# Trainium2, FFT mixer and convolution experts on eight cores: set-up pieces of the first image moved, both group means one product later, a stencil half moved into the last norm chain

## The chip, the cores and the metric

One Trainium2 chip; the program runs on 8 of its cores (two dies, cores 0 to 3 and 4 to 7). Every core has TensorE (PE, matmuls into PSUM banks; its weight loads are shown as PEld), VectorE (DVE), ScalarE (ACT), GpSimd (POOL) and SyncE (SP), which issues the transfers. Each engine runs its own queue in order, and the engines meet only at semaphores. The metric is the device time of the slowest core, in microseconds (us).

## The reference

Two blocks, each behind a group norm over 32 groups, are added to x (16 images of 32 x 32 pixels, 384 channels):

```python
x = x + L0(gn(x))
x = x + L1(gn(x))

# L0
h = einsum('bhwc,cm->bhwm', x, w_pw1)                  # 384 -> 768
h = star_scale * maximum(h, 0) ** 2 + star_bias;  bias = h
f = rfft2(h, axes=(1, 2), norm='ortho')                # 8 blocks of 96 channels
o1r = relu(xr @ w1[0] - xi @ w1[1] + b1[0]);  o1i = relu(xi @ w1[0] + xr @ w1[1] + b1[1])
o2r = softshrink(o1r @ w2[0] - o1i @ w2[1] + b2[0]);  o2i = softshrink(o1i @ w2[0] + o1r @ w2[1] + b2[1])
y = irfft2(o2r + 1j * o2i, s=(H, W)) + bias
return einsum('bhwm,mc->bhwc', y, w_pw2)               # 768 -> 384

# L1
xc = conv1(x)                                          # 384 -> 16, 1 x 1
h = mean(xc) @ H_w.T + H_b;  g = softmax over the two largest of 4 gates
experts: for f in 1, 2, 4, 8: down(convl(up(xc, f)))   # bilinear up, 3 x 3, bilinear down
out = sum(Es * reshape(g, (E, B, 1, 1, 1)))            # gates of other images too
return conv2(out)                                      # 16 -> 384
```

The reshape of g takes the gates in another order than the experts' images, so a core needs the gates of four images to finish its own two.

## The kernel before, in words

Each core runs six images one after the other (NI = 6): four whose gates it needs, then its own two. The last of them (image 5, the second own image) has nothing behind it, so its end is the end of the kernel. The order of work is written by hand, one queue per engine (`@block.tensor`, `@block.scalar`, `@block.vector`, `@block.gpsimd`, `@block.sync`), with semaphores between them; nothing plans it.

**One image.** The first pointwise product runs over 16 tiles, 0 to 15: two channel halves of 384 by eight tiles of 128 tokens (`pw1`, nine matmuls per tile, L599 to L601; the first half of the first image goes by thirds through eight banks). ScalarE takes the relu (L981), ScalarE or GpSimd the square. VectorE's `fold_rows` makes sums and differences of two tiles (L1143, L1145), always for an odd tile and the one ahead of it. Then come twelve *fold products* on TensorE (`transform`, eight matmuls each, L628), called g0 to g11 in the texts below: the Fourier transform along one axis, folded. ScalarE copies half of each result (L1001), VectorE does the additions of the fold (L1153, L1155), and the fold is finished on VectorE for even ones (`fold_even`) and on GpSimd for odd ones. A fold product waits until the fold before it has been taken out of the banks:

```python
pe.wait_ge(hid_ready, NT * b + RT * (m + 1))
ge(pe, fold_sb, 4 * HT * b + 2 * tile + parity)
```

g0 to g5 need the first channel half only, and in the first image stand behind tiles 10 to 15; g6 to g11 need tiles 8 to 15 folded by `fold_rows`, and stand beside the units of the spectral network. In all later images g0 to g5 stand two tiles earlier (behind tiles 8 to 13). The names of the rows for this: `hid` is the hidden image, `mix` the fold's buffers, `spec` the spectrum.

The spectral network follows in eight units u: first layer (`layer1_x`, `layer1_y`, L648, L658), relu on ScalarE (`hidden`), an upper and a lower part of the result for exact products, second layer (`layer2_x`, `layer2_y`, L678 to L691), the softshrink on VectorE (`shrunk`, L1178, L1182). Its lower parts are subtracted on GpSimd (L1615; and L1622 for the input of the second pointwise product). Then the second pointwise product (`pw2`, groups of three matmuls called `pw2_part`, L711 to L713), transfers that regroup rows and columns, and the inverse transforms, which run beside the tiles of the next image.

**Set-up in the first image.** `signed_weights` on ScalarE (called behind tile 13, `n == NT + 5`) makes the negative copies of the first-layer weights w1 (L1065) and of the second-layer weights w2x, w2y (L1066, L1067), and then the upper parts of the two latter (L1069, L1070). TensorE waits for all three signs (`setup_act` at 3) ahead of the first unit. On VectorE `stencils_out` (four products, L1419, and one sum, L1422) stands ahead of tile 8's slot, and `layer2_biases` (five small instructions, L1379 to L1383, and the lower parts of the second-layer weights, L1386, two of them) stands behind the last `fold_rows` of the image, in unit 0 and ahead of g6's fold. `setup_act`, `w2_hi_sb`, `w2_sb` are the semaphores of these.

**The change of image.** In `pw2` of each image but the last, TensorE also makes the two group means of the norm of the next image (`group_mean`, L583, two small matmuls): the first averages the means, then VectorE's chain `within` (L1239 to L1245: a sum, a difference, a square, a sum) makes what the second averages, `variance` (L1249) and a root on GpSimd follow. Both stand behind a row of three `pw2_part`, the first behind row HT, the second behind row HT + 1, so that nine matmuls stand between them.

**The end.** Behind the last inverse transform VectorE adds the residual (L1215), takes the statistics (L1220, L1234) and runs the norm chain of the last image; `scaled_conv1` (L1272) scales the conv1 weights by it. TensorE makes the first half of the first own image's stencil, the two means, `mean_through` (six small matmuls for a bias, L846), `conv1` of the second own image in two halves (12 matmuls, L838), and after that the second half of the first own image's stencil (`stencil(0, 1)`, five products over one bank, L863, NV = 5). ScalarE and VectorE shift conv1's result into the taps (`shifted`, L1047 and L1050; `unshifted`, L1361), the stencils of the second own image read those, `expert_out` (ScalarE) and `expert_lo` (VectorE) take a finished stencil half out, and twelve output products (`conv2`, L874) with twelve additions (`output`, L1374) end it, three for each half of each own image (KC = 3). Each addition is followed by a transfer of 256 KB (L574).

The two queues around the end, before (TensorE, then VectorE):

```python
mean_through(1, front_bank[1]); conv1(1, 0); conv1(1, 1); stencil(0, 1)
for n in range(0, KC): conv2(n)
...
expert_lo(0, 0); unshifted(1, 0); unshifted(1, 1); expert_lo(0, 1)
for n in range(KC): output(n)
```

## Time and profile before

| what | value |
| --- | --- |
| time, median of 3 runs | 808.47 us (807.98 to 809.03) |
| the profiled execution's own time | 805.82 us |
| spans of cores 0 to 7 in it | 803.9, 803.6, 802.1, 803.7, 802.7, 801.9, 802.9, 802.9 us |
| mean granted clock of the cores | 0.990 to 0.996 |
| TensorE matmul / weight load busy | 761.9 us (95%) / 651.4 us (81%) |
| VectorE busy | 579.5 us (72%) |
| ScalarE / GpSimd busy | 332.8 us (41%) / 347.6 us (43%) |
| HBM read / written | 32.25 / 11.01 MB |

The profile is of one execution; its own time stands between the median and the spans, and a sum that is made from its rows is made against that time. Busy shares are means over the whole span. A row of a timeline names an engine, a line of the kernel, an operation, the result and its operands by name, sizes as partitions x elements, and how many instructions of that line ran in a row (x4); what stands in brackets behind it is the time for which the engine had nothing to do ahead of it, and what it waited for. PEclk is the clock that TensorE was granted, 1.00 being 2.4 GHz and 0.50 being 1.2 GHz. A chain of waits goes back from the last instruction, at each step to what released it:

```profile
PE 72%; DVE 14%; issue 6%; DMA 3%; ACT 2%; SPq 1%; POOL 1%; DVEq 0%; POOLq 0%; ACTq 0%
```

### The profile page before, as it was taken

To read this page: it belongs to the slowest core of one execution; us is meant where nothing else is said; L and a number is where in the kernel's file an instruction comes from. 1 tells how busy PE (TensorE), PEld (TensorE's weight loads), DVE (VectorE), ACT (ScalarE), POOL (GpSimd) and SP (SyncE) were. 2 spreads that over 40 slices of the span, in tenths; PEclk is the share of its full clock that TensorE was granted. 3 is DMA by queue.
4 is the path that set the end of the run, shared out by engine and by line. 5 is a ranking of instruction groups with operands and counts; after the bars stand their busy time and mean duration, and the time that the engine had idled before them with its cause. 6 is when DMAs were issued, how large, how long until landed. Compare 5 with 4: busy or idle time off the path is not lost.

```text
span 803.7 us, 13379 instructions; the slowest of 8 cores (801.9 to 803.9 us)
## 1 busy us (share of the span) xinstructions
PE 761.9 (95%) x4846; PEld 651.4 (81%) x4846; DVE 579.5 (72%) x1419; ACT 332.8 (41%) x677; POOL 347.6 (43%) x504
## 2 busy tenths in 40 slices
PE   1989999999999999999999999999999999999986
PEld 0977679898779898779898779898779898778953
DVE  5678777468988468978468978468987578974455
ACT  2455442434452434452434452434452434453212
POOL 1238645036555036555036555037555036555000
PEclk9999999999999999999999999999999999999988
DMA  8431100520300430300520300520300420120004
GB/s 236 62 113 44 36 1 22 170 73 15 104 19 22 158 85 15 102 20 23 173 70 15 103 20 22 169 74 15 104 18 22 166 77 15 25 97 22 8 0 157
DMA packets 31668, 54.16 MB, mean 67 GB/s; under 512 B 9812, under 2 KB 21268, under 8 KB 31476
## 3 DMA queue, kind: packets, MB, share of 16 engines
q1 hardware_dynamic: 31604, 53.31, 22.5%
q8 instruction: 40, 0.66, 0.3%
q14 instruction: 24, 0.20, 0.1%
HBM read 32.25 MB, written 11.01 MB: 54 GB/s over the span
## 4 chain that ended last, share of the span: by engine, by line
PE 72%; DVE 14%; issue 6%; DMA 3%; ACT 2%; SPq 1%; POOL 1%; DVEq 0%; POOLq 0%; ACTq 0%
PE bank L648 8%; PE bank L628 7%; PE bank L711 5%; PE bank L713 5%; PE bank L712 5%; PE bank L691 5%; PE bank L658 4%; PE bank L599 4%; PE bank L601 4%; PE bank L600 4%; PE bank L804 3%; PE bank L764 3%; PE bank L678 3%; DVE mix_soft L1182 2%; PE bank L680 2%
## 5 line engine op out<-in xcount | busy, mean ns | idle before, releaser
L1615 POOL TENSOR_TENSOR mid_lo<-mid,mid_hi 128x288 fp32r<-128x288 f32 (+1 forms) x144 | 111.7, 779 | 116.5 <-ACT mid_hi L1016 113.3
L1600 POOL TENSOR_TENSOR hid<-hid 128x384 f32<-128x384 f32 x48 | 43.9, 915 | 228.8 <-ACT hid L981 228.8
L1622 POOL TENSOR_TENSOR mix_lo<-mix_soft,mix_hi 128x512 fp32r<-128x512 f32 x72 | 91.9, 1307 | 27.7 <-ACT mix_hi L1027 27.7
L711 PE MATMUL bank<-w_pw_hi,mix_hi 128*128 128x384 f32 x288 | 99.2, 344 | 0.0
L648 PE MATMUL bank<-spec,w 96*128 96x288 f32 (+1 forms) x384 | 98.4, 399 | 0.0
L713 PE MATMUL bank<-w_pw_hi,mix_lo 128*128 128x384 f32 x288 | 96.8, 336 | 0.0
L712 PE MATMUL bank<-w_pw_lo,mix_hi 128*128 128x384 f32 x288 | 96.7, 336 | 0.0
L599 PE MATMUL bank<-w_pw_hi,xn_hi 128*128 128x384 f32 x264 | 93.2, 353 | 0.0
L601 PE MATMUL bank<-w_pw_hi,xn_lo 128*128 128x384 f32 x264 | 88.7, 336 | 0.0
L600 PE MATMUL bank<-w_pw_lo,xn_hi 128*128 128x384 f32 x264 | 88.6, 336 | 0.0
L628 PE MATMUL bank<-tab,hid 128*128 128x136 f32 x576 | 82.0, 285 | 5.1 <-DVE mix L1155 5.1
L628 PEld LDWEIGHTS bank<-tab,hid 128*128 128x128 f32 x576 | 72.2, 190 | 15.3 <-issue 10.3
L981 ACT ACTIVATE hid<-bank 128x384 f32<-128x384 f32 x96 | 46.8, 490 | 88.3 <-PE bank L601 82.1
L648 PEld LDWEIGHTS bank<-spec,w 96*128 96x128 f32 x384 | 69.3, 189 | 15.7 <-issue 4.4
L1014 ACT ACTIVATE mid<-bank,bias1x 128x288 f32<-128x288 f32 (+1 forms) x96 | 46.8, 488 | 82.2 <-PE bank L648 82.2
L1182 DVE SCALAR_TENSOR_TENSOR mix_soft<-bank,below_at,mix_soft 96x288 f32<-96x288 f32 (+1 forms) x144 | 71.6, 497 | 5.1
L1143 DVE TENSOR_TENSOR hid<-hid 128x384 f32<-128x384 f32 x48 | 27.6, 575 | 63.2 <-ACT hid L984 63.1
L1178 DVE SCALAR_TENSOR_TENSOR mix_soft<-bank,bias,spec 96x288 f32<-96x288 f32 (+1 forms) x144 | 70.1, 487 | 2.0 <-PE bank L691 2.0
L678 PE MATMUL bank<-mid_hi,w2x_hi 128*96 128x288 f32 (+1 forms) x192 | 59.5, 310 | 5.0 <-DVE mix_soft L1182 2.7
L1016 ACT ACTIVATE mid_hi<-mid 128x288 fp32r<-128x288 f32 (+1 forms) x144 | 62.0, 431 | 4.6
L1001 ACT ACTIVATE mix<-bank 128x272 f32<-128x272 f32 x72 | 28.7, 398 | 76.5 <-PE bank L628 76.4
L1027 ACT ACTIVATE mix_hi<-mix_soft 128x512 fp32r<-128x512 f32 x72 | 40.0, 618 | 47.0 <-DVE mix_soft L1196 45.0
(182 smaller groups left out, 1661.8 us busy)
## 6 DMA issues: line engine op xcount, KB each, us to landing
xin<-in_x SPq DMA_DIRECT2D x33, 512.0 KB, 6.3
by_row<-mix SPq DMA_DIRECT2D x40, 192.0 KB, 5.0
spec<-by_row SPq DMA_DIRECT2D x40, 192.0 KB, 3.9
spec<-spec SPq DMA_DIRECT2D x36, 136.0 KB, 2.3
mix_soft<-spec SPq DMA_DIRECT2D x36, 72.0 KB, 2.0
mix_soft<-spec SPq DMA_DIRECT2D x36, 64.0 KB, 2.0
x_last<-in_x SPq DMA_DIRECT2D x3, 512.0 KB, 6.6
out<-xin SPq DMA_DIRECT2D x6, 256.0 KB, 2.5
```

Source lines behind the costliest of these rows:

```text
L599: mm(o, hi, w_pw1_hi[:, k, cols], start=(k == 0), stop=False)
L600: mm(o, hi, w_pw1_lo[:, k, cols], start=False, stop=False)
L601: i = mm(o, xn_lo[:, k, t], w_pw1_hi[:, k, cols], start=False, stop=(k == KC - 1))
L628: i = mm(col_bank[t // 2][:, t % 2 * 2 * NFOLD:(t % 2 + 1) * 2 * NFOLD], hid_m[m][:, 2 * t + 1 - parity, j * P:(j + 1) * P], fold_table_sb ...
L648: t = mm(o, w1_of[r][:, kb, 0:P], spec[:, slot(kb), r, lo:hi], start=(r == 0), stop=(r == 1))
L678: mm(o, w2x_hi[:, kb, cols], upper, start=True, stop=False)
L711: mm(o, hi, w_pw2_hi[:, k, :], start=(k == 0), stop=False)
L712: mm(o, hi, w_pw2_lo[:, k, :], start=False, stop=False)
L713: t = mm(o, lo, w_pw2_hi[:, k, :], start=False, stop=(k == 2 * HT - 1))
L1182: v.scalar_tensor_tensor(into, z, below_at[:, kb, part:part + 1], into, ALU.min, ALU.add).then_inc(soft_sb, 1)
L1615: g.tensor_tensor(mid_lo[at_], mid[at_], mid_hi[u // 4][at_], ALU.subtract).then_inc(mid_lo_sb, 1)
L1622: g.tensor_tensor(kept_of(mix_lo[tile], half), kept_of(mix_soft[tile], half), kept_of(mix_hi[:, tile], half), ALU.subtract).then_inc(mix_s ...
```

## The change

Three places change. In the first image ScalarE's block of five set-up instructions becomes three functions, called behind tiles 12, 13, 14 and 15 (`signed_weights` now the signs of w2x and w2y, `upper_weights` one upper part each, `signed_first` the sign of w1). On VectorE the four stencil products go two tiles later (behind the fold of tile 10's slot), their sum into a function of its own one tile later again (tile 11), the biases ahead of tile 15's slot (behind tile 14), the first lower part behind tile 15's slot, and only the second lower part stays behind the last `fold_rows`. In `pw2` both group means come one `pw2_part` (three matmuls) later. At the end the second stencil half of the first own image goes from behind conv1 into the norm chain, one of its five products between the two means and four behind the second; the output products are grouped 4, 2, 3, 3 around the pieces of the last two stencil halves (3, 3, 3, 3 before); ScalarE's and VectorE's `expert_out(0, 1)` and `expert_lo(0, 1)` come ahead of the shifts of the second own image, and VectorE does six outputs ahead of `expert_lo(1, 0)` where it did three. No instruction is added or taken away, and no transfer is moved.

```diff
--- before.py
+++ after.py
@@ -744,10 +744,10 @@
                 for k in range(HT, 2 * HT):
                     for i in OUT_ORDER[0:3]:
                         pw2_part(b, i, k)
-                    if b < NI - 1 and k == HT:
-                        group_mean(b + 1, mv[:, :, 0], mv1, gm1_ps, small_bank)
-                    if b < NI - 1 and k == HT + 1:
-                        group_mean(b + 1, around, chain1, gv1_ps, small_bank)
+                        if b < NI - 1 and (k, i) == (HT + 1, OUT_ORDER[0]):
+                            group_mean(b + 1, mv[:, :, 0], mv1, gm1_ps, small_bank)
+                        if b < NI - 1 and (k, i) == (HT + 2, OUT_ORDER[0]):
+                            group_mean(b + 1, around, chain1, gv1_ps, small_bank)
                 for k in range(HT, 2 * HT):
                     for i in OUT_ORDER[3:7]:
                         pw2_part(b, i, k)
@@ -953,15 +953,16 @@
 
             stencil(0, 0)
             group_mean(last, mv[:, :, 0], mv2, gm2_ps, front_bank[0])
+            stencil(0, 1, slice(0, 1))
             group_mean(last, around, chain2, gv2_ps, front_bank[1])
+            stencil(0, 1, slice(1, NV))
             mean_through(1, front_bank[1])
             conv1(1, 0)
             conv1(1, 1)
-            stencil(0, 1)
-            for n in range(0, KC):
+            for n in range(0, 4):
                 conv2(n)
             stencil(1, 0)
-            for n in range(KC, 2 * KC):
+            for n in range(4, 2 * KC):
                 conv2(n)
             stencil(1, 1, slice(0, 2))
             for n in range(2 * KC, 3 * KC):
@@ -1062,12 +1063,15 @@
             def signed_weights():
 
                 act.wait_ge(const_in, 16 * NCONST)
-                fn(w1[:, :, 0], w1[:, :, 2], ACT.Copy, scale=-1.0).then_inc(setup_act, 1)
                 fn(w2x_raw[BS:P, :, 0:BS], w2x_raw[BS:P, :, 0:BS], ACT.Copy, scale=-1.0).then_inc(setup_act, 1)
                 fn(w2y_raw[:, :, 0:BS], w2y_raw[:, :, 0:BS], ACT.Copy, scale=-1.0).then_inc(setup_act, 1)
-                act.wait_ge(setup_act, 3)
-                fn(w2x_hi[:, :, :], w2x_raw, ACT.Copy).then_inc(w2_hi_sb, 1)
-                fn(w2y_hi[:, :, :], w2y_raw, ACT.Copy).then_inc(w2_hi_sb, 1)
+
+            def upper_weights(n):
+                act.wait_ge(setup_act, n + 1)
+                fn((w2x_hi, w2y_hi)[n][:, :, :], (w2x_raw, w2y_raw)[n], ACT.Copy).then_inc(w2_hi_sb, 1)
+
+            def signed_first():
+                fn(w1[:, :, 0], w1[:, :, 2], ACT.Copy, scale=-1.0).then_inc(setup_act, 1)
 
             def iteration(b):
                 tail, more, own = b > 0, b < NI - 1, b - 1 - NGATE
@@ -1082,8 +1086,14 @@
                     relu(b, n)
                     for group in groups_beside(b, n):
                         fold_copy(b, *group)
+                    if not tail and n == NT + 4:
+                        signed_weights()
                     if not tail and n == NT + 5:
-                        signed_weights()
+                        upper_weights(0)
+                    if not tail and n == NT + 6:
+                        upper_weights(1)
+                    if not tail and n == NT + 7:
+                        signed_first()
                 for u in range(UNITS + 1):
                     for group in group_of(u, 0):
                         fold_copy(b, *group)
@@ -1123,9 +1133,9 @@
             act.wait_ge(c2_loaded, 16)
             fn(c2_parts, c2_in, ACT.Copy).then_inc(c2_hi_ready, 1)
             expert_out(0, 0)
+            expert_out(0, 1)
             shifted(1, 0)
             shifted(1, 1)
-            expert_out(0, 1)
             expert_out(1, 0)
             expert_out(1, 1)
 
@@ -1381,9 +1391,11 @@
                     v.tensor_copy(bias2_tiles[0:BS, HT * m:HT * (m + 1), :], bias2[:, HB * m:HB * m + HT, :]).then_inc(bias2_read, 1)
                 dve.wait_ge(bias2_read, 2)
                 v.tensor_scalar(above_at[:, :, :], bias2[:, :, :], -1.0, LAM, ALU.mult, ALU.add).then_inc(bias2_step, 1)
-                for n, (lower, upper, raw) in enumerate(((w2x_lo, w2x_hi, w2x_raw), (w2y_lo, w2y_hi, w2y_raw))):
-                    dve.wait_ge(w2_hi_sb, n + 1)
-                    v.tensor_tensor(lower[:, :, :], raw, upper[:, :, :], ALU.subtract).then_inc(w2_sb, 1)
+
+            def lower_weights(n):
+                lower, upper, raw = ((w2x_lo, w2x_hi, w2x_raw), (w2y_lo, w2y_hi, w2y_raw))[n]
+                dve.wait_ge(w2_hi_sb, n + 1)
+                v.tensor_tensor(lower[:, :, :], raw, upper[:, :, :], ALU.subtract).then_inc(w2_sb, 1)
 
             def layer2_bias_rows():
 
@@ -1418,6 +1430,8 @@
                     rows_out = setup_bank[0:SK, e * KK * R:(e + 1) * KK * R].rearrange("p (d o) -> p d o", o=R)
                     v.tensor_tensor(taps_out[:, e], rows_out.unsqueeze(1).to_broadcast([SK, NV, KK, R]),
                                     across_sb[:, e].unsqueeze(3).to_broadcast([SK, NV, KK, R]), ALU.mult).then_inc(stencil_step, 1)
+
+            def stencils_summed():
                 dve.wait_ge(stencil_step, E)
                 v.tensor_reduce(stw[:, :, :].rearrange("p e (v o) -> p (e v) o", o=R), taps_out.rearrange("p e v d o -> p (e v) o d"),
                                 AX.X, ALU.add).then_inc(setup_dve, 1)
@@ -1435,16 +1449,22 @@
                         gate_columns()
                 fold_rows(b, NT - 1)
                 for n in range(NT, 2 * NT):
-                    if (b, n) == (0, NT):
-                        stencils_out()
                     for tile, parity in groups_beside(b, n):
                         fold(b, tile, parity)
                         if parity == 0:
                             fold_even(b, tile)
                     if tail and n - NT < 2 * KC:
                         residual(b - 1, n - NT)
+                    if (b, n) == (0, NT + 2):
+                        stencils_out()
+                    if (b, n) == (0, NT + 3):
+                        stencils_summed()
                     if n % 2 == 1 and n < 2 * NT - 1:
                         fold_rows(b, n)
+                    if (b, n) == (0, NT + 6):
+                        layer2_biases()
+                    if (b, n) == (0, NT + 7):
+                        lower_weights(0)
                     for i in range(2) if tail and n == 2 * NT - 2 else ():
                         bn_x1(b - 1, i)
                 for u in range(UNITS + 1):
@@ -1477,7 +1497,7 @@
                             bn_x1(b - 1, 4)
                     elif u == 0:
                         fold_rows(b, 2 * NT - 1)
-                        layer2_biases()
+                        lower_weights(1)
                     for group in group_of(u, 1):
                         fold(b, *group)
                         fold_even(b, group[0])
@@ -1574,13 +1594,13 @@
             last_copy = slice(COPIES[2], SK)
             v.tensor_tensor(c2_parts[last_copy, :], c2_in[last_copy], c2_parts[last_copy, :], ALU.subtract).then_inc(c2_ready, 1)
             expert_lo(0, 0)
+            expert_lo(0, 1)
             unshifted(1, 0)
             unshifted(1, 1)
-            expert_lo(0, 1)
-            for n in range(KC):
+            for n in range(2 * KC):
                 output(n)
             expert_lo(1, 0)
-            for n in range(KC, 3 * KC - 1):
+            for n in range(2 * KC, 3 * KC - 1):
                 output(n)
             expert_lo(1, 1)
             for n in range(3 * KC - 1, 4 * KC):
```

## Rows read from the trace of the kernel before

**Rows 1.** Timeline of ScalarE, first image: start, us, line, op, out<-in, idle before.
```profile
40.94 0.40 ACT L1001 ACTIVATE mix<-bank 128x272 f32<-128x272 f32 x1 [0.44 <-PE bank L628]
...
50.43 0.83 ACT L1065 ACTIVATE w<-w 96x768 f32<-96x768 f32 x1
...
54.83 0.47 ACT L981 ACTIVATE hid<-bank 128x384 f32<-128x384 f32 x1
```

**Rows 2.** Timeline of VectorE, the same stretch.
```profile
38.87 1.34 DVE L1419 TENSOR_TENSOR mix<-bank,mix 96x240 f32<-96x240 f32 x4
...
42.49 0.43 DVE L1153 TENSOR_TENSOR mix<-bank,mix 128x272 f32<-128x272 f32 x1
...
45.18 0.44 DVE L1153 TENSOR_TENSOR mix<-bank,mix 128x272 f32<-128x272 f32 x1 [0.43 <-ACT mix L1001]
...
47.88 0.44 DVE L1153 TENSOR_TENSOR mix<-bank,mix 128x272 f32<-128x272 f32 x1 [0.72 <-ACT mix L1001]
...
55.63 0.44 DVE L1153 TENSOR_TENSOR mix<-bank,mix 128x272 f32<-128x272 f32 x1 [3.09 <-ACT mix L1001]
...
60.71 0.44 DVE L1379 TENSOR_SCALAR below_at<-bias 96x16 f32<-96x16 f32 x1
...
64.18 0.43 DVE L1153 TENSOR_TENSOR mix<-bank,mix 128x272 f32<-128x272 f32 x1
...
66.92 0.44 DVE L1153 TENSOR_TENSOR mix<-bank,mix 128x272 f32<-128x272 f32 x1 [1.84 <-ACT mix L1001]
```

**Rows 3.** Timeline of TensorE, the same stretch: fold products.
```profile
56.69 1.17 PE L628 MATMUL bank<-tab,hid 128*128 128x136 f32 x8 [2.33 <-DVE mix L1155]
...
60.85 1.19 PE L628 MATMUL bank<-tab,hid 128*128 128x136 f32 x8
...
65.23 1.17 PE L628 MATMUL bank<-tab,hid 128*128 128x136 f32 x8 [1.46 <-DVE mix L1155]
```

**Rows 4.** Timeline of TensorE at the second change of image: group means.
```profile
253.46 0.28 PE L583 MATMUL bank<-mv,tab 128*128 128x3 f32 x2
...
255.76 0.38 PE L583 MATMUL bank<-gst,tab 128*128 128x3 f32 x2 [0.35 <-DVE gst L1245]
```

**Rows 5.** Busy time by stretch, TensorE: us, PE busy (x), PEclk, DMA share, GB/s.
```profile
775.00:776.00 1.00, 0.12 (x2) 0.73 0.00 0
```

**Rows 6.** Timeline of TensorE at the end.
```profile
773.44 0.39 PE L583 MATMUL bank<-mv,tab 128*128 128x3 f32 x2 [0.76 <-DVE mv L1234]
...
776.41 1.12 PE L846 MATMUL bank<-gst,c1w_sb 128*96 128x1 f32 x6 [1.29 <-DVE c1w_sb L1272]
777.39 7.80 PE L838 MATMUL bank<-x_last,c1w_sb 128*96 128x512 f32 x12
...
788.62 2.95 PE L863 MATMUL bank<-mix 96*96 96x512 f32 x10
```

**Rows 7.** Timeline of TensorE, conv1 of the first own image.
```profile
727.50 5.39 PE L838 MATMUL bank<-xin,xn_place 128*96 128x512 f32 x12
```

**Rows 8.** Timeline of VectorE at the second change of image.
```profile
253.97 0.29 DVE L1241 TENSOR_SCALAR gst<-mv,gst 128x3 f32<-128x3 f32 x1
254.30 1.21 DVE L1243 TENSOR_TENSOR gst<-gst 128x3 f32<-128x3 f32 x1
```

**Rows 9.** Timeline of VectorE at the end.
```profile
774.32 0.17 DVE L1243 TENSOR_TENSOR gst<-gst 128x3 f32<-128x3 f32 x1
...
797.38 2.48 DVE L1374 TENSOR_TENSOR x_last<-bank,x_last 128x512 f32<-128x512 f32 x4
```

**Rows 10.** Timeline of GpSimd at the second change of image.
```profile
247.94 7.54 POOL L1622 TENSOR_TENSOR mix_lo<-mix_soft,mix_hi 128x512 fp32r<-128x512 f32 x6 [4.19 <-ACT mix_hi L1027]
```

**Rows 11.** Busy time by stretch, all engines: us, PE, PEld, DVE, ACT, POOL busy, PEclk, DMA.
```profile
54.00:57.00 3.00, 0.67 (x6) 0.38 (x4) 1.30 (x4) 2.50 (x6) 1.62 (x3) 1.00 0.50 111
```

**Rows 12.** Timeline of ScalarE at the end.
```profile
785.22 1.35 ACT L1047 ACTIVATE mix<-bank,small 32x480 f32<-32x480 f32 x2 [0.87 <-PE bank L838]
```

**Rows 13.** Timeline of TensorE on core 1 at the end: conv1.
```profile
778.69 6.90 PE L838 MATMUL bank<-x_last,c1w_sb 128*96 128x512 f32 x12
```

## The prediction

> **What bounds the kernel now.** I read the waits by engine first, then the chain of waits in order of time, then the timelines of single engines where that chain leaves TensorE. In the steady images the chain is one matmul behind the other, so only stretches in which TensorE waits can give time, and the change touches three of them.
>
> In the first image the chain runs over VectorE. ScalarE is shut from 50.43 to 54.83 with five set-up instructions [rows 1], VectorE waits 3.09 us behind them and another 1.84 us later [rows 2], and TensorE's fold product g5 starts at 56.69 after 2.33 us of nothing [rows 3]. Between 60.71 and 64.18 VectorE does set-up alone [rows 2].
>
> At each change of image TensorE waits ahead of the second group mean: the first runs at 253.46, the second at 255.76 [rows 4]. There are five such changes.
>
> At the end, TensorE waits for the norm of the last image between 772.5 and 777.4, its granted clock falls to half in that gap (mean 0.73 from 775 to 776, so at about 775.5 [rows 5]), and the 12 conv1 matmuls behind it take 7.80 us [rows 6], where the 12 of the first own image took 5.39 [rows 7].
>
> All sums are made against the profiled execution: 805.82 us, the span of core 0 (803.9) and 1.9 around it. The shown median, 808.47, is 2.65 above that; I carry the difference over unchanged. No DMA is moved, so SP's queue keeps its order; on POOL's queue nothing moves either.
>
> **First image.** I replay the queues of core 0 with measured durations, g0 to g11 being the twelve folds.
> - The stencil products (1.34, x4) and their sum stood at 38.87, ahead of tile 9's pair and of fold g0 at 42.49 [rows 2]. The copy for g0 was there at 41.34 [rows 1], so g0 now starts there: 1.1 earlier.
> - The four products now stand behind g0's finish, ahead of g1. g1, which had waited 0.43 for its copy, starts at 45.0 instead of 45.18 [rows 2]. The sum (about 1.2) then stands ahead of tile 11's pair and of g2: 48.1 instead of 47.88 [rows 2]. By g2 the lead is gone and 0.2 is lost.
> - ScalarE's block (4.40 us from 50.43 to 54.83 [rows 1]) is now four pieces behind tiles 12 to 15: 1.4, 1.5, 0.7 and 0.75 us by the same instructions. TensorE's step there is a fold product (1.16) and a tile (1.56), 2.72 us, in which ScalarE has 1.4 to 1.9 us of its own; each piece fits, with up to 0.3 us of delay to the next relu, which the two front banks absorb. ScalarE's new waits are for its own instruction just before, and VectorE's lower halves come 3 us and more behind the upper ones that they wait for. VectorE no longer has the 3.09 us wait, so g4 starts at 53.5 instead of 55.63 [rows 2] and product g5 at 54.6 instead of 56.69 [rows 3]: 2.1 earlier.
> - That lead is spent again. The biases (0.93) and the first lower half (1.67), both parts of the stretch 60.71 to 64.18 [rows 2], now stand ahead of tile 15's pair, and product g6 needs that pair: 60.98 against 60.85 [rows 3]. TensorE's new wait for the sign of w1, behind tile 15, ends near 57.0; first-layer products are queued behind it and end at 60.1, so it is covered by 0.9 us of waiting for the pair.
> - Behind the pair only the second lower half (0.87) is left ahead of g6, which starts when its copy comes, 62.7, instead of 64.18 [rows 2]. Product g7 then waits for the first-layer products alone: 63.9 instead of 65.23 [rows 3]. The wait ahead of 66.92 [rows 2] stays. From there to 91.8 VectorE works without a gap, so what is gained by g7 is kept: **1.3 us**.
>
> Bounds: if both of VectorE's waits went, 3.09 + 1.84 = 4.9; if the lower half and the biases pushed g6 by their whole 2.6 us and nothing came back, -1.3 (a loss). I take 1.3 as the replay ends there; my own range for it is 2.3 to -0.5.
>
> **Group means.** Both products move by one group of three matmuls (0.52 us); nine stay between them, so at first sight the wait only moves. What the first mean releases decides. VectorE's L1243 takes 1.21 us at 254.30 [rows 8] and 0.17 at the end of the kernel, where POOL is idle [rows 9]. It ends at 255.51, 0.03 behind the last of POOL's six subtractions (247.94 + 7.54 = 255.48 [rows 10]); in the four other changes it is the same. So the chain's end is set by POOL, not by when it began. With the first mean 0.52 later, at 253.98, L1241 would start at 254.49 instead of 253.97 [rows 8] inside the last subtraction and, I assume, be held to 255.5 as well; L1243 then needs 0.17, and the second mean can run at 255.96. TensorE's nine matmuls end at 255.76 instead of 255.24, so the wait shrinks from 0.52 to 0.20: 0.32 x 5 = **1.6 us**. Bounds: 0 if the chain shifts rigidly; 0.52 x 5 = 2.6 if it doesn't shift. What follows is covered: the first drain that VectorE does behind the chain waits for TensorE anyway, and the next image's rows are ready some 4 us ahead of need.
>
> The Trainium skill (SBUF — State Buffer, "Who interferes with whom") says that a VectorE instruction with two SBUF inputs contends with a GpSimd instruction that reads SBUF, and one with a single SBUF input only in a two-port mode. L1243, with two inputs, agrees (1.21 against 0.17). L1241 has one; were it not held, the second mean would run as early as 255.76 and this term would be 2.6, the total 801.3.
>
> **The end.** The five products of the second half of the first own image's stencil leave the place behind conv1 (which ends at 777.39 + 7.80 [rows 6]) for the norm chain: one product (0.85) between the means, and four (1.96) behind the second, of the 2.8 that a half takes (2.95 with the drain of its last [rows 6]). The first mean still runs at 773.44 [rows 6]; 0.85 fits before the second, 1.30 later. The four end at 776.8, where the bias products could start at 776.41 [rows 6], so the norm chain loses 0.4; these products, 0.98 at the low clock, then take 0.5, and conv1 starts at 777.4 as before (777.39 [rows 6]). TensorE now works 2.8 of the 4.9 us that were idle, in gaps of 1.1 at most. In the first image it did 0.67 us of work in 3 at 1.00 [rows 11]; at the end 0.5 came after longer idleness [rows 5]. I take it that the clock holds 2.4 GHz. Conv1 then takes 5.1 and ends at 782.5, with the stencil half already done: 2.8 for the half and 2.5 for the clock.
>
> Two waits take some back. The next stencil (788.62 before [rows 6]) needs ScalarE's copies of the last conv1 half, about 1.6 us behind it (L1047 1.35 for two, and a small one [rows 12]): 784.3, after four output products instead of three have filled 1.1. Then the third group of output products waits 0.3 for VectorE, which does six outputs before it. The last four outputs (2.48 [rows 9]) end at 795.6 instead of 799.86: 4.2 on core 0. On core 1 conv1 took only 6.90 [rows 13], so the same working gives 3.0, and it ends last then, near 800.6 against 803.9: **3.3 us** for the slowest core. Bounds: with the clock low as before from 775.5 to 782.3, the half costs double in the chain and the gain is 0.9; with core 0 the last, 4.2.
>
> Sum: 1.3 + 1.6 + 3.3 = 6.2; 805.82 - 6.2 = 799.6 for the profiled execution, 808.47 - 6.2 = **802.3** for the median.
>
> **Rivals.**
> 1. The clock falls on a late core all the same. For: the first mean is followed by work for under a microsecond, then another gap. Against: no gap longer than 1.1 is left. Half of core 0's low stretch (775.5 to 782.3) costs 1.7: the end gives 1.6; all of it leaves 0.9: 804.0 to 804.7.
> 2. The first image gives nothing. For: every piece is still on VectorE's queue, and the lead of 2.1 is spent by tile 15's pair; POOL's folds could hold the moved pieces as its subtraction held L1243. Against: VectorE's idle time falls by 1.5 in the replay. 803.6, or 804.1 with 0.5 lost.
> 3. The means' wait only moves (the edit doesn't do what it says): 1.6 gone, 803.9.
> 4. Slower: the broken-up work in the norm chain lets the clock fall and it doesn't come back in the tail. From 775.5 on TensorE has some 15 us of work at 2.4 GHz (1.9 of stencil and bias, conv1's 5.1, the other stencil's 5.6 and 3.2 of output products); all of it at 1.2 adds 15, less some 2.5 of waits that it fills: about 815. Each us at 1.2 costs a half, so it decides once the low stretch lasts over 12.4 us. Against: in the old tail the clock rose again within conv1 (7.80 us, not 10.2 [rows 6]).
>
> **Chances.** Forecast (800.8 to 803.5) 0.5; rival 1 0.2; rival 2 0.13; rival 3 0.1; rival 4 0.03; two of the first three together, 805.3 or more, 0.04. The range that should hold the time 8 times in 10 reaches over the first three rivals and down to the better bound of the means and 1 us more in the first image: 799.8 to 805.4. A measurement of this kernel tells 0.2%, 1.6 us, from no change: faster (under 806.85) 0.9, within 0.06, slower 0.04.
>
> **What would show it.** ScalarE: no run of five set-up instructions; product g5 near 54.6, g7 near 63.9, and the whole first image 1.3 shorter. At each change the second mean's wait near 0.2, with L1243 short and L1241 long. At the end: 12 matmuls of conv1 in 5.1 to 5.4 on every core at clock 1.00, the next stencil near 784.3, and the last output near 795.6 on core 0. The forecast is wrong where a conv1 still shows 6.9 or more, where g7 is not earlier than 65.2, or where the second mean still comes 2.3 behind the first.

## The result and the profile after

The changed kernel takes 803.88 us (median of 8 runs, 802.07 to 806.85), the kernel before 808.37 in the same comparison: the ratio is 0.9938, with an interval of 0.9918 to 0.9959, so 5.0 us less (3.3 to 6.6). The medians alone are 4.5 apart: one long run of the kernel before, 812.87, weighs in the ratio. Executions in which one die was held at a much lower clock are left out of all ratios and medians here. The forecast was 802.3, in a range of 799.8 to 805.4.

The first view is the span and mean granted clock of each core, of which these four matter (the others lie between 793.1 and 797.2 us, at 0.997 or 0.998):

```profile
core 0: 795.4 us, clock 0.997
...
core 3: 800.8 us, clock 0.990
...
core 5: 799.7 us, clock 0.992
...
core 7: 795.2 us, clock 0.998
```

Before, all eight cores lay within 2.0 us and at 0.990 to 0.996. Now six cores are 5.7 to 10.5 us shorter, and two, with a clock like that of before, are only 2.2 and 2.9 shorter and end last. What the six lack to 1.00 lies at the very end of the kernel: on core 0 the clock is 0.50 from 792 on, where TensorE has no matmul left.

**The first image** (TensorE, core 0; answers to [rows 3], with the first-layer product between them):

```profile
54.49 1.16 PE L628 MATMUL bank<-tab,hid 128*128 128x136 f32 x8
56.92 2.18 PE L648 MATMUL bank<-spec,w 96*128 96x288 f32 x8 [1.26 <-issue]
...
60.63 1.19 PE L628 MATMUL bank<-tab,hid 128*128 128x136 f32 x8 [0.41 <-DVE hid L1155]
...
63.42 1.17 PE L628 MATMUL bank<-tab,hid 128*128 128x136 f32 x8
```

Product g5 is 2.2 earlier than before (56.69), g6 0.2 (60.85), g7 1.8 (65.23). The 1.26 ahead of L648 is the new wait for the sign of w1: the view names no releaser, but ScalarE makes the sign in 0.83 us from 55.99, and L648 starts 0.1 behind its end. The wait ahead of g6 is for tile 15's pair. VectorE's queue shows why that is late; it has the first lower part (L1398) ahead of the pair (L1153, L1155) and the second behind it (answers to [rows 2]):

```profile
57.32 1.75 DVE L1398 TENSOR_TENSOR w2x_lo<-spec,w2x_hi 128x1536 fp32r<-128x1536 f32 x1
58.99 0.84 DVE L1153 TENSOR_TENSOR hid<-hid 128x384 f32<-128x384 f32 x1
59.86 0.71 DVE L1155 SCALAR_TENSOR_TENSOR hid<-hid 128x384 f32<-128x384 f32 x1
60.50 1.08 DVE L1398 TENSOR_TENSOR w2y_lo<-spec,w2y_hi 128x768 fp32r<-128x768 f32 x1
62.35 0.44 DVE L1163 TENSOR_TENSOR mix<-bank,mix 128x272 f32<-128x272 f32 x1 [0.78 <-ACT mix L1002]
```

**The second change of image**, core 0: TensorE's two means, VectorE's held difference (L1251, L1241 before) and its square, GpSimd's last two subtractions (answers to [rows 4], [rows 8] and [rows 10]):

```profile
252.12 0.28 PE L583 MATMUL bank<-mv,tab 128*128 128x3 f32 x2
...
254.11 0.38 PE L583 MATMUL bank<-gst,tab 128*128 128x3 f32 x2
```

```profile
252.63 1.03 DVE L1251 TENSOR_SCALAR gst<-mv,gst 128x3 f32<-128x3 f32 x1
253.69 0.17 DVE L1253 TENSOR_TENSOR gst<-gst 128x3 f32<-128x3 f32 x1
```

```profile
251.09 2.54 POOL L1642 TENSOR_TENSOR mix_lo<-mix_soft,mix_hi 128x512 fp32r<-128x512 f32 x2
```

On this core the second mean comes 1.99 behind the first at all five changes, where it came 2.30 to 2.47 behind before (on core 3 the third change stays at 2.33). GpSimd's subtractions end at 251.09 + 2.54 = 253.63; L1251, though started at 252.63, ends at 253.66, and L1253 is short.

**The end** of TensorE on core 0, where the clock held (answers to [rows 6]):

```profile
769.90 0.38 PE L583 MATMUL bank<-mv,tab 128*128 128x3 f32 x2 [0.76 <-DVE mv L1244]
770.15 1.08 PE L863 MATMUL bank<-xn_place,mix 96*96 96x512 f32 x2
771.20 0.39 PE L583 MATMUL bank<-gst,tab 128*128 128x3 f32 x2
771.44 2.15 PE L863 MATMUL bank<-xn_place,mix 96*96 96x496 f32 x8
773.45 0.65 PE L846 MATMUL bank<-gst,c1w_sb 128*96 128x1 f32 x6
773.96 5.37 PE L838 MATMUL bank<-x_last,c1w_sb 128*96 128x512 f32 x12
...
780.95 3.03 PE L863 MATMUL bank<-mix 96*96 96x512 f32 x10 [0.69 <-ACT mix L1051]
```

And the same on core 3, the slowest, with TensorE's busy time and granted clock (PEclk, ahead of the DMA share) in two stretches of it:

```profile
769.73 0.38 PE L583 MATMUL bank<-mv,tab 128*128 128x3 f32 x2 [0.75 <-DVE mv L1244]
...
771.27 3.87 PE L863 MATMUL bank<-xn_place,mix 96*96 96x496 f32 x8
774.98 1.10 PE L846 MATMUL bank<-gst,c1w_sb 128*96 128x1 f32 x6
775.94 8.26 PE L838 MATMUL bank<-x_last,c1w_sb 128*96 128x512 f32 x12
...
785.82 3.03 PE L863 MATMUL bank<-mix 96*96 96x512 f32 x10 [0.70 <-ACT mix L1051]
```

```profile
769.00:772.00 3.00, 2.27 (x8) 0.92 0.00 0
772.00:775.00 3.00, 3.00 (x9) 0.50 0.00 0
```

On core 0 the next stencil comes 11.05 behind the first mean, where it came 15.18 behind before (788.62 - 773.44; 13.98 to 15.18 on the eight cores). On core 3 it comes 16.09 behind: the clock falls to 1.2 GHz at about 771.5, in the middle of full work, and stays there for 10.2 us (summed over stretches of 1 us). On core 5 it falls for 6.8 us, and the stencil comes 14.39 behind. In the kernel before it fell on all eight cores, for 3.4 or 6.8 us, and conv1 took 6.90 to 7.80 on every one.

### The profile page after: what moved, and what is told of

Read it like the earlier page. It is cut to its first block, busy times and chain, and to the rows that moved or that the text cites. A ratio compares the mean times of both kernels' runs of the same rounds, so it can differ in the third digit from the quotient of the medians.

```text
span 800.8 us, 13379 instructions; the slowest of 8 cores (793.1 to 800.8 us)
## 1 busy us (share of the span) xinstructions
PE 765.1 (96%) x4846; PEld 652.4 (81%) x4846; DVE 576.7 (72%) x1419; ACT 332.4 (42%) x677; POOL 348.0 (43%) x504
## 4 chain that ended last, share of the span: by engine, by line
PE 83%; DVE 14%; issue 1%; ACT 1%; DMA 1%; SPq 0%; DVEq 0%; POOL 0%; ACTq 0%
PE bank L648 8%; PE bank L628 8%; PE bank L711 7%; PE bank L712 6%; PE bank L713 6%; PE bank L599 6%; PE bank L601 5%; PE bank L600 5%; PE bank L691 5%; PE bank L658 5%; PE bank L804 4%; PE bank L764 3%; PE bank L678 3%; DVE mix_soft L1192 2%; PE bank L680 2%; PE bank L679 2%
## 5 line engine op out<-in xcount | busy, mean ns | idle before, releaser
L648 PE MATMUL bank<-spec,w 96*128 96x288 f32 (+1 forms) x384 | 98.5, 399 | 1.3 <-issue 1.3
L648 PEld LDWEIGHTS bank<-spec,w 96*128 96x128 f32 x384 | 69.5, 190 | 16.9 <-issue 5.6
L628 PEld LDWEIGHTS bank<-tab,hid 128*128 128x128 f32 x576 | 72.2, 190 | 12.2 <-issue 7.8
L1153 DVE TENSOR_TENSOR hid<-hid 128x384 f32<-128x384 f32 x48 | 27.9, 581 | 63.7 <-ACT hid L985 63.6
```

The lines of the kernel that those rows point to most:

```text
L628: i = mm(col_bank[t // 2][:, t % 2 * 2 * NFOLD:(t % 2 + 1) * 2 * NFOLD], hid_m[m][:, 2 * t + 1 - parity, j * P:(j + 1) * P], fold_table_sb ...
L648: t = mm(o, w1_of[r][:, kb, 0:P], spec[:, slot(kb), r, lo:hi], start=(r == 0), stop=(r == 1))
```

## The experiments

**Each part alone.** Three kernels, each with one part of the change and all else as before.

```diff
@@ e1: ScalarE and VectorE in the first image
+                    if not tail and n == NT + 4:
+                        signed_weights()
...
+                    if not tail and n == NT + 7:
+                        signed_first()
...
@@ e2: the group means
+                        if b < NI - 1 and (k, i) == (HT + 1, OUT_ORDER[0]):
+                            group_mean(b + 1, mv[:, :, 0], mv1, gm1_ps, small_bank)
...
@@ e3: the end
             group_mean(last, mv[:, :, 0], mv2, gm2_ps, front_bank[0])
+            stencil(0, 1, slice(0, 1))
             group_mean(last, around, chain2, gv2_ps, front_bank[1])
+            stencil(0, 1, slice(1, NV))
...
```

> Only the first image's part of the change. The trace of the whole change shows 1.9 us less between the first and the last fold product of the first image, on every core. Theory: this lead reaches the end, 808.4 - 1.9 = 806.5, and all else of the trace is that of before. Rival: the lead is taken back later, because the slowest core is set by the clock in the tail: 808.4.

> Only the two group means one product later. Theory: the second mean comes 1.99 behind the first at the five changes of image (2.31 before), and 0.32 x 5 = 1.6 us reach the end: 806.8. Rival: part of it is a wait that only moves into the next image's first tiles: 807.6 to 808.4.

> Only the stencil half in the norm chain, with the outputs' order. Theory: where the clock holds a core ends 4.2 earlier, where it falls about 1; some cores of eight fall in every execution and one of them is the slowest, so the kernel gains 1.0 to 1.5: 807.0 to 807.4. Rival: the clock holds without the two other parts, as the tail then stands elsewhere in time: 804.2 to 805.

| kernel | ratio to before | us less |
| --- | --- | --- |
| e1, first image only | 0.9966 (0.9953 to 0.9979) | 2.7 (1.7 to 3.8) |
| e2, means only | 0.9978 (0.9968 to 0.9988) | 1.8 (1.0 to 2.6) |
| e3, end only | 0.9997 (0.9982 to 1.0012) | 0.2 (-1.0 to 1.5) |

The three add up to 4.7, the whole change gave 5.0. The first part gave more than the expected 1.9, which its interval holds, the means what was expected, the end nothing that can be told from zero. In e3's profile the clock holds in the tail on six cores and falls on two, and one of the two is the slowest:

```profile
773.79 0.38 PE L583 MATMUL bank<-mv,tab 128*128 128x3 f32 x2 [0.76 <-DVE mv L1235]
...
780.07 8.19 PE L838 MATMUL bank<-x_last,c1w_sb 128*96 128x512 f32 x12
...
789.87 2.35 PE L863 MATMUL bank<-mix 96*96 96x512 f32 x5 [0.69 <-ACT mix L1051]
```

(TensorE's timeline, core 4 of e3, the slowest.) The next stencil is 16.08 behind the first mean, later than the 15.18 of core 0 before, the longest there. The expectation of 1.0 to 1.5 for e3 took the fallen core to gain 1; it loses 0.9 or more there.

**Which gap lets the clock fall.** Ahead of the norm chain TensorE still waits three times: 0.69 us ahead of the last image's back transform, 0.67 ahead of its inverse rows, 0.76 ahead of the first mean. e4 fills all three with added products (results not used), e6 only the two earlier ones (the first down to 0.16), and e5 adds nothing, but takes one product of the stencil half ahead of the first mean.

```diff
@@ e4 (e6: without the last filler)
+            filler(3)
             for t in range(NT):
                 back(last, t)
+            filler(3)
             for n in range(2 * KC):
                 inverse_rows(last, n)
             stencil(0, 0)
+            filler(3)
             group_mean(last, mv[:, :, 0], mv2, gm2_ps, front_bank[0])
@@ e5
+            stencil(0, 1, slice(0, 1))
             group_mean(last, mv[:, :, 0], mv2, gm2_ps, front_bank[0])
-            stencil(0, 1, slice(0, 1))
+            stencil(0, 1, slice(1, 2))
             group_mean(last, around, chain2, gv2_ps, front_bank[1])
-            stencil(0, 1, slice(1, NV))
+            stencil(0, 1, slice(2, NV))
```

> The whole change, and nine added products (128x128 by 128x384, results not used) in the three gaps of TensorE ahead of the last norm chain: three ahead of the last image's back transform, three ahead of its inverse rows, three ahead of the first mean. Theory: these gaps of 0.7 us each are why the clock fell on two of eight cores; filled, conv1 takes 5.4 on all eight, no core's span is over 798, and the time is about 799.5. Rival: the clock falls on some cores whatever stands in the gaps (the short products of the norm chain, or chance): conv1 of 7 to 8 on one to three cores, and 803.9 or a little more.

> The whole change, but of the stencil half one product stands ahead of the first mean, one between the means and three behind the second; nothing is added, and the two earlier gaps (ahead of the back transform and of the inverse rows) stay open. Theory L (the last gap, 0.76 us ahead of the first mean, is what lets the clock fall): conv1 of 5.4 on all eight cores, about 799.3. Theory E (the two earlier gaps are): one to three cores with conv1 of 7 to 8.3, about 803.6. If all three gaps count together, falls become rarer, and the time is between.

> The whole change, with three added products in each of the two earlier gaps and none ahead of the first mean. Theory E: conv1 of 5.4 on all cores, 799.5. Theory L: one to three cores with conv1 of 7 to 8.3, and 803.9. If all three count together: between.

| kernel | gaps open | median, us | ratio to before | conv1 over 6 us in the profile |
| --- | --- | --- | --- | --- |
| whole change | all three | 803.88 | 0.9938 (0.9918 to 0.9959) | 2 cores |
| e4 | none | 799.34 | 0.9889 (0.9873 to 0.9905) | none |
| e5 | the two earlier | 799.26 | 0.9890 (0.9877 to 0.9904) | none |
| e6 | the last | 802.45 | 0.9928 (0.9910 to 0.9946) | 4 cores |

TensorE's timeline of e5, core 7, its slowest:

```profile
759.49 2.84 PE L789 MATMUL bank<-tab,mix 128*128 128x128 f32 x24 [0.69 <-ACT mix L995]
763.00 5.60 PE L804 MATMUL bank<-tab,spec 128*128 128x128 f32 x48 [0.67 <-ACT spec L1008]
768.43 3.88 PE L863 MATMUL bank<-xn_place,mix 96*96 96x512 f32 x12
772.16 0.38 PE L583 MATMUL bank<-mv,tab 128*128 128x3 f32 x2
...
775.65 5.37 PE L838 MATMUL bank<-x_last,c1w_sb 128*96 128x512 f32 x12
```

And e6, core 7, its slowest:

```profile
759.02 2.84 PE L789 MATMUL bank<-tab,mix 128*128 128x128 f32 x24 [0.16 <-ACT mix L1000]
...
771.68 0.38 PE L583 MATMUL bank<-mv,tab 128*128 128x3 f32 x2 [0.76 <-DVE mv L1250]
...
773.22 3.88 PE L863 MATMUL bank<-xn_place,mix 96*96 96x496 f32 x8
...
777.90 8.24 PE L838 MATMUL bank<-x_last,c1w_sb 128*96 128x512 f32 x12
```

In e5 the two earlier waits stand as they were and the one ahead of the mean is gone, and no conv1 takes more than 5.37. In e6 it is the other way round, and four do. e4 and e6 differ by the last filler alone: with it no conv1 is long, without it four are, and filling the two earlier waits by themselves gains nothing that can be told (e6 against the whole change). Theory L holds: the 0.76 us ahead of the first mean are what lets the clock fall. More runs say the same. e4, e5 and the later e7, e8, e11 and e12 close that gap, and in 24 runs of these every core's mean clock is 0.995 or more; in all eight runs of the whole change two to four cores are at 0.994 or less, and the slowest core is always one of them, and in each of e6's five at least one is. So one product moved ahead of the first mean is worth about another 4 us. Conv1 also starts earlier, 3.49 behind the first mean in e5 and 4.06 in the whole change, but e4, which keeps the later start, takes no longer than e5 in all: the gain is the clock's, within what a run can tell.

**What the end is worth when the clock holds.** e10 has only the end's part, with e5's order in it.

```diff
@@ e10, against before (outputs and ScalarE's order as in the change)
+            stencil(0, 1, slice(0, 1))
             group_mean(last, mv[:, :, 0], mv2, gm2_ps, front_bank[0])
+            stencil(0, 1, slice(1, 2))
             group_mean(last, around, chain2, gv2_ps, front_bank[1])
+            stencil(0, 1, slice(2, NV))
```

> Only the tail's part of the change, with the stencil half spread one, one and three; first image and means as before. Theory (with the clock held in the tail that part is worth what the prediction gave core 0, 4.2): 804.0, conv1 of 5.4 on all cores, while the clock still falls in the first image on some. Rival (the slowest core is then set by something else): 806 and more.

It takes 803.52, a ratio of 0.9948 (0.9933 to 0.9963): 4.2 us less (3.0 to 5.4), conv1 5.37 on all eight cores. In the profiled run its slowest core, core 0 with 801.6, is set by something else: the clock falls in the first image, here for 10.2 us. The rows are busy time by stretch, all engines (TensorE's clock is the third number from the right):

```profile
54.00:57.00 3.00, 0.67 (x5) 0.38 (x3) 1.03 (x3) 2.77 (x6) 1.34 (x3) 1.00 0.00 0
57.00:60.00 3.00, 3.00 (x13) 2.45 (x14) 2.93 (x10) 0.56 (x2) 1.76 (x6) 0.71 0.92 286
60.00:63.00 3.00, 3.00 (x10) 1.44 (x10) 2.93 (x7) 1.73 (x4) 3.00 (x5) 0.50 0.73 203
```

From g0 to g11 that core takes 44.23 us, core 1 of the same execution 40.97. It falls behind the wait of 2.33 ahead of g5 that ScalarE's block makes. In the kernel before, the clock had fallen in the first image on five of the eight cores of the profiled execution, for 3.4 us each: on cores 2, 4, 5 and 6 near 56 to 57, at a cost of 0.1 (g0 to g11 in 41.05 to 41.08), on core 1 later, at a cost of 1.6 (the mean was 0.57 from 65 to 69, and g0 to g11 took 42.60). In e1, e9 and the whole change it falls on no core in the first image.

**The first image taken apart.** e9 has ScalarE's pieces and none of VectorE's moves. e8 (on e4) puts both lower parts behind the pair and the sign of w1 one tile earlier.

```diff
@@ e9, against before: ScalarE only
+                    if not tail and n == NT + 4:
+                        signed_weights()
                     if not tail and n == NT + 5:
-                        signed_weights()
+                        upper_weights(0)
...
@@ e8, against the whole change
-                    if (b, n) == (0, NT + 7):
-                        lower_weights(0)
...
                         fold_rows(b, 2 * NT - 1)
+                        lower_weights(0)
                         lower_weights(1)
...
                     if not tail and n == NT + 6:
-                        upper_weights(1)
+                        signed_first()
                     if not tail and n == NT + 7:
-                        signed_first()
+                        upper_weights(1)
```

> Only ScalarE's set-up in pieces; VectorE's set-up stays where it was before, means and tail as before. Theory (the five instructions in a row on ScalarE were the stall, and the lower parts ahead of tile 15's pair took back what VectorE's moves gave): g0 to g11 takes 39.1 or less, as in the whole change (40.97 before), the clock no longer falls in the first image, and the time is 805.4, as with the whole first part. Rival (VectorE's moves carry half): g0 to g11 takes 40 and the time is 807.

> All three gaps filled; in the first image both lower parts stand behind tile 15's pair, and ScalarE's sign of w1 comes behind tile 14, ahead of the second upper part. Theory (the lead of 2.1 was spent by the lower part ahead of the pair, as the prediction said): fold product g6 starts 1.5 earlier, near 58.9 on core 0's time, 1.0 to 1.5 of it reach g11, and the time is 798.2. Rival: GpSimd's subtractions behind the odd folds set the second layer of the first unit, g6 is early and g8 is not: 799.5.

e9: 804.72, ratio 0.9962 (0.9949 to 0.9976), the same as e1. From g0 to g11 it takes 38.52 us, the whole change 39.09, before 40.97. So in the trace ScalarE's pieces alone gain 2.45 in the first image, and VectorE's moves give 0.57 of it back: in e9 product g6 starts at 60.07, right behind the first-layer products, without the wait for the pair.

e8: g6 at 58.24, 18.81 behind g0 (20.76 in the whole change), but g7 waits 0.95, as the second lower part stands ahead of g6's fold, and g0 to g11 takes 38.41. Its first mean, at 130.74, is 0.71 less behind g0 than in e4. The time is 799.26 against e4's 799.34, ratios 0.9889 and 0.9889: 0.7 us can't be told there. The expectation of 1.0 to 1.5 was too high; its rival (GpSimd, nothing gained) is refused by the trace, though the time can't tell the two apart.

**The means once more.** e7 is e4 with both means a further group of three products later.

```diff
-                        if b < NI - 1 and (k, i) == (HT + 1, OUT_ORDER[0]):
+                        if b < NI - 1 and (k, i) == (HT + 1, OUT_ORDER[1]):
...
-                        if b < NI - 1 and (k, i) == (HT + 2, OUT_ORDER[0]):
+                        if b < NI - 1 and (k, i) == (HT + 2, OUT_ORDER[1]):
```

> All three gaps filled, and both group means one further group of three products later, so that the first mean ends behind the place where VectorE's chain is held. Theory (GpSimd's last subtraction is the fixed mark that the chain is held to): the chain then takes 1.3 us as at the end of the kernel, less than nine products take, the wait of 0.20 goes to nothing, and five of them are 1.0: 798.5. Rival: the wait stays at 0.2 as the hold moves along (799.5), or the later means make the next image's tiles wait (over 800).

It takes 798.07, 1.3 less than e4 (ratio to before 0.9878, 0.9864 to 0.9892; e4's interval overlaps it). The two means, on core 0:

```profile
252.94 0.28 PE L583 MATMUL bank<-mv,tab 128*128 128x3 f32 x2
254.73 0.28 PE L583 MATMUL bank<-gst,tab 128*128 128x3 f32 x2
```

On this core they stand 1.79 apart at all five changes, the 0.20 of waiting gone. VectorE's difference took 0.51 instead of 1.03 and ended at 253.96; GpSimd's subtractions ended at 253.93.

**Together.** e11 is the whole change with e5's order, e7's means and e8's first image, and nothing added; e12 also puts the second lower part behind g6's fold.

```diff
@@ e12, against e11
                         fold_rows(b, 2 * NT - 1)
                         lower_weights(0)
-                        lower_weights(1)
...
+                    if not tail and u == 1:
+                        lower_weights(1)
```

> The whole change with the stencil half spread one, one and three, both means one further group of products later, and the first image's two lower parts behind tile 15's pair with the sign of w1 behind tile 14. Nothing is added. By the runs so far 799.3 less 1.0 for the means and 0 to 0.7 for the first image: 797.6 to 798.3. Rival: the clock falls again on some core, as the tail stands elsewhere in time: over 800.

> As the kernel before it, but the second lower part stands behind g6's fold. Theory (g7's wait of 0.95 was this instruction): g7 0.9 earlier, and 0.5 to 0.9 of it reach g11: 797.2 where the other gives 797.8. Rival: GpSimd's subtractions of the first unit set the rest, no change.

| kernel | median, us | ratio to before | g0 to g11, us |
| --- | --- | --- | --- |
| e11 | 796.90 | 0.9866 (0.9849 to 0.9884) | 38.41 |
| e12 | 796.68 | 0.9861 (0.9843 to 0.9879) | 38.10 |

e11 beats both kernels: 10.8 us less than before (9.4 to 12.2), a little more than was expected of it, and no core's mean clock is under 0.996. In e12 g7 comes 1.0 earlier, near the expected 0.9, but of that 0.3 reaches g11 (g8 as early as g7, then g9 waits 0.46 for a fold), and the two times can't be told apart.

## Why the prediction came out as it did

**First image: the place was right, the size too small.** The replay gave g5 at 54.6 (54.49), g6 at 60.98 (60.63), g7 at 63.9 (63.42), and TensorE's wait for the sign of w1 to near 57.0 (56.92). The gain at g7 was taken as 1.3 and was 1.8, as the pair came 0.35 earlier than replayed and the first-layer products behind it 0.13 faster; it was kept to the first mean, as said. What the step missed is the clock. It read the granted clock of core 0 alone, 1.00 [rows 11], and took that for all; on five other cores of that same execution it falls in this image. Such a fall cost a core 0.1 us where it came near 56 to 57 (four cores), 1.6 where it came at 65, with full work behind it (core 1), and 3.3 on e10's core 0, and the slowest core is what is timed. The trace of core 0 shows 1.8 to 1.9, the timed part 2.7 (1.7 to 3.8). That interval holds both, so it isn't shown that the clock adds anything to the gain here.

The step also took VectorE's moves and ScalarE's pieces as one. e9 shows that ScalarE's pieces alone give more. That the lead "is spent again" by the instructions ahead of tile 15's pair was seen rightly; that leaving VectorE alone avoids it was not asked.

**Group means: right in mechanism and size.** Forecast was a wait of 0.20 instead of 0.52 and 1.6 us; on core 0 the second mean is 0.31 to 0.33 less behind the first at four changes and 0.48 less at the third, and e2 gave 1.8 (1.0 to 2.6). The assumption that L1241 would be held to the end of GpSimd's subtraction was the choice between 1.6 and 2.6. It held: 253.66 against 253.63, and in e7 253.96 against 253.93. The Trainium skill (SBUF — State Buffer, "Who interferes with whom") has a VectorE instruction with one SBUF input contend with GpSimd only in a two-port mode. This one reads one 128x3 tensor from SBUF and took 1.03, against 0.23 for the same line at the end of the kernel; by that rule it ran in such a mode, unless its per-partition scalar, which lies in SBUF too, counts as a second input. No run here tells which.

**The end: the step that failed.** The term was 3.3 and rested on the sentence "I take it that the clock holds 2.4 GHz". Its own sign of being wrong, a conv1 of 6.9 or more, is there on two cores (8.26 and 7.18). Where the clock holds, the working is good: conv1 was put at 5.1 and took 5.37, the next stencil was put 10.9 behind the first mean and came 11.05 behind it, and the last output was put 4.2 earlier, measured from there, and came 3.8 earlier. (The 2.5 that it gives to the clock is 2.7 by its own numbers, 777.39 + 7.80 - 782.5; the sum doesn't rest on it.) With conv1 at 5.37 on every core, and starting some 0.6 earlier than in the change, e10 gives 4.2 for the kernel. In the change as made the clock falls, by the cores' mean clock, on two to four cores of every execution, and e3 gives 0.2 (-1.0 to 1.5). That was rival 1, at a chance of 0.2. Its argument against, that no gap longer than 1.1 is left, doesn't carry: the gap of 0.76 ahead of the first mean was in the rows [rows 6] and was left open, and that one decides (e4 against e6, and e5). Rival 1's size was too kind as well. It let the low stretch end where it had ended before and left a gain of 0.9. On core 5, with 6.8 us of low clock, the stencil comes 14.39 behind the first mean, 0.3 to 0.8 sooner than on the five cores of before with as long a stretch (14.68 to 15.18), but 0.4 later than on core 5 itself, whose stretch was 3.4 then. On core 3 the stretch is 10.2 us, and the stencil comes 0.9 later than on the worst core of before.

**The sum.** 6.2 less was forecast and 5.0 measured. By the parts alone, 1.4 more in the first image stood against 3.1 less at the end, so that the time came near the forecast is in part luck: the largest term is almost all missing. The time by itself decides nothing between the rivals. 803.88 is rival 3's 803.9, lies just under rival 1's 804.0 to 804.7 and just over the forecast's 800.8 to 803.5. The parts decide. Rivals 2 and 3 are refused by e1 and e2, and rival 1 is what happened at the end. Rival 4 (a clock that stays low in the tail for over 12.4 us) is refused: the longest low stretch over that work was 10.2 us.

**What stays open.** Why two cores fall and six don't. Cores 3 and 7 run the same order with their first means at 769.73 and 769.77; one falls, the other holds. Nothing in the kernel's own rows tells them apart, and no run here did.

## What to carry to other kernels

Read the granted clock of every core, not of the slowest alone, in each stretch where TensorE waits: a kernel whose time is its slowest core's pays for a fall that happens on any of them. Before adding cover inside a chain of waits, look at the wait just ahead of the chain; here one of five moved products, put in front of the first mean instead of behind it, was worth about 4 us, nearly as much as the whole change. And where a small instruction ends at the same time whatever its start, find whose end it is held to: that fixed mark says how far the work around it can be moved for nothing.

## What was not expected of the hardware

The fall of the clock differs between cores that run the same program within 0.04 us of each other, each measured from its own start. It lasts 3.4 us in the first image and 3.4 or 6.8 at the end in the kernel before, and 6.8 or 10.2 at the end after the change: there it came on two cores instead of eight, and on one of them it stayed longer than on any before. On core 3 it came while TensorE was fully busy, some 1.8 us behind the last gap, and the stencil's eight products in the norm chain then took 3.87 instead of 2.15.
